# A wavelet mix in windows: edge products that read the block tiles in quarters, and a tail projected with stationary weights

## The diff under test

The edge products of windows 0, 1 and 2 read the 20 rows they need out of the tiles of windows 1, 2 and 3, each in another quarter of 32 partitions (0, 1 and 3). For this the coefficients of windows 2 and 3 stand in other orders, and the analysis and synthesis matrices are there in three orders. Only the edge of window 3 (the tail of the series) has no tile of its own. It is projected apart: one product with `w_sb` as the stationary side and the tail columns of the four pairs as the moving side, which leaves channels on the partitions; VectorE turns it with four transposes in blocks of 32x32 into quarter 2 of `tail_sb`; ScalarE makes the high part and GpSimd the low part. GpSimd no longer copies edge columns. The order on TensorE and VectorE is changed as shown, and the special bank order of the last group is gone.

```diff
-TILES = WINDOWS + 1
-EDGE = WINDOWS
+TAIL = WINDOWS
+TILE_ORDER = [0, 1, 2, TAIL, 3]
+TILES = len(TILE_ORDER)
+TAIL_QUAD = 2
...
+FIRST, REST = list(range(HALO_COLS)), list(range(HALO_COLS, WINDOW))
+OWN = [FIRST + REST, REST[0:QUAD] + FIRST + REST[QUAD:], REST + FIRST]
+ORDER_OF = [0, 0, 1, 2]
+AT = [0, WINDOW, WINDOW, 0]
+OWN_AT = [0, WINDOW, WINDOW + HALO_COLS, HALO_COLS]
+EDGE_QUAD = [0, 1, 3, TAIL_QUAD]
+EDGE_ROW = [0, 0, QUAD - HALO_COLS, 0]
...
-BANK[GROUPS - 1] = [0, 1, 1, 0, 1]
...
         def _(pool):
...
-                nc.gpsimd.tensor_tensor(edges_of(g, p)[:, 1, 0:HALO_COLS], halo, own, ALU.add)
-                nc.gpsimd.tensor_copy(edges_of(g, p)[:, 0, 0:HALO_COLS], coefs[:, WINDOW:WINDOW + HALO_COLS])
-                nc.gpsimd.tensor_copy(edges_of(g, p)[:, 2:4, 0:HALO_COLS], ...)
                 nc.gpsimd.tensor_tensor(own, halo, own, ALU.add).then_inc(seamed, 1)
+            def split_tail(turn, g):
+                pool.wait_ge(biased, (turn * GROUPS + g + 1) * WINDOWS)
+                pool.wait_ge(tail_hi_copied, turn * GROUPS + g + 1)
+                nc.gpsimd.tensor_tensor(tail_lo[tail_rows, :], tail_sb[tail_rows, :],
+                                        tail_hi[tail_rows, :].bitcast(fp32), ALU.subtract).then_inc(tail_lo_copied, 1)
+                pool.wait_ge(tail_lo_copied, turn * GROUPS + g + 1)
...
                         add_bias(turn, g, w)
+                        if w == WINDOWS - 1:
+                            split_tail(turn, g)
                         seam_ahead(w)
...
         def _(pe):
...
+            def project_tail(turn, g, first):
+                ps = wait_for_bank(turn, g, TILE_ORDER.index(TAIL), first)
+                at = (g % COEF_SETS) * PAIRS
+                nc.tensor.matmul(ps[:, 0:PAIRS * QUAD], w_sb[:, :],
+                                 coefs_sb[:, at:at + PAIRS, PART_COLS:PART_COLS + QUAD],
+                                 start=True, stop=True).then_inc(projected, 1)
...
             def synthesise_edges(turn, g):
-                group = turn * GROUPS + g
-                pe.wait_ge(lo_copied, group * TILES + TILES)
-                for step, (weight, moving) in enumerate(((edge_lo, proj_hi), (edge_hi, proj_lo), (edge_hi, proj_hi))):
+                pe.wait_ge(tail_lo_copied, turn * GROUPS + g + 1)
+                source_hi, source_lo = proj_hi[1:] + [tail_hi], proj_lo[1:] + [tail_lo]
+                for step, (weight, moving) in enumerate(((edge_lo, source_hi), (edge_hi, source_lo),
+                                                         (edge_hi, source_hi))):
                     for w in range(WINDOWS):
-                        quad = slice(w * QUAD, (w + 1) * QUAD)
-                        mm = nc.tensor.matmul(synth_ps[:, w, :], weight[quad, :], moving[EDGE][quad, :],
+                        rows = quad(EDGE_QUAD[w])
+                        mm = nc.tensor.matmul(synth_ps[:, w, :], weight[rows, :], moving[w][rows, :],
                                               start=False, stop=step == 2)
...
                     project(turn, g, 0, first)
-                    synthesise_behind(2)
+                    synthesise_behind(3)
                     analyse_ahead(0)
+                    edges_behind()
                     project(turn, g, 1, first)
-                    synthesise_behind(3)
                     analyse_ahead(1)
-                    edges_behind()
+                    synthesise(turn, g, 0, first)
                     project(turn, g, 2, first)
                     analyse_ahead(2)
-                    synthesise(turn, g, 0, first)
+                    synthesise(turn, g, 1, first)
+                    project_tail(turn, g, first)
                     project(turn, g, 3, first)
                     analyse_ahead(3)
-                    synthesise(turn, g, 1, first)
-                    project(turn, g, EDGE, first)
+                    synthesise(turn, g, 2, first)
...
+            def copy_tail_high(turn, g):
+                act.wait_ge(turned, turn * GROUPS + g + 1)
+                nc.scalar.activation(tail_hi[tail_rows, :], tail_sb[tail_rows, :], ACT.Copy).then_inc(tail_hi_copied, 1)
...
             def turn_of(turn, first=False):
                 for g in range(GROUPS):
...
+                    for w in range(WINDOWS):
+                        copy_high(turn, g, w, first)
+                    copy_tail_high(turn, g)
...
+            def turn_tail(turn, g, first):
+                group = turn * GROUPS + g
+                ps = proj_ps[BANK[g][TILE_ORDER.index(TAIL)]]
+                dve.wait_ge(projected, group * TILES + (TILE_ORDER.index(TAIL) + 1))
+                if not (first and g == 0):
+                    dve.wait_ge(tail_lo_copied, group)
+                for q in range(PAIR // QUAD):
+                    last = nc.vector.transpose(
+                        tail_sb[tail_rows, :].rearrange("k (p e) -> k p e", e=PAIR)[:, :, quad(q)],
+                        ps[quad(q), 0:PAIRS * QUAD].rearrange("e (p k) -> e p k", k=QUAD))
+                last.then_inc(turned, 1)
...
-                    edge_behind()
                     split_low(turn, g, 0)
                     scale_ahead(0)
+                    add_behind(0)
+                    add_behind(1)
                     split_low(turn, g, 1)
                     scale_ahead(1)
-                    add_behind(0)
-                    add_behind(1)
+                    add_behind(2)
+                    add_behind(3)
                     split_low(turn, g, 2)
                     scale_ahead(2)
-                    add_behind(2)
+                    turn_tail(turn, g, first)
                     split_low(turn, g, 3)
                     scale_ahead(3)
-                    add_behind(3)
```

More of the change, by code:

```diff
@@ L3 @@
 from contextlib import ExitStack
+import itertools
 import numpy as np
@@ L48 @@
                   np.float32)
+FIRST, REST = list(range(HALO_COLS)), list(range(HALO_COLS, WINDOW))
+OWN = [FIRST + REST, REST[0:QUAD] + FIRST + REST[QUAD:], REST + FIRST]
+ORDERS = len(OWN)
+ORDER_OF = [0, 0, 1, 2]
[3 more added lines that the diff above has]
+EDGE_ROW = [0, 0, QUAD - HALO_COLS, 0]
+SEAM_OWN = PART_COLS + OWN_AT[2] + QUAD
 def level_matrices(n):
@@ L99, in window_matrices, with tile_before, component_runs @@
         s[c, :] = synthesis[i][t0:t0 + WINDOW, CORE[i] + k]
+    halo = a[:, WINDOW:COLS]
+    a = [np.concatenate([a[:, 0:WINDOW], halo], 1)] + [np.concatenate([halo, a[:, OWN[v]]], 1) for v in (1, 2)]
     edge = np.zeros((WINDOWS, QUAD, WINDOW), np.float32)
-    edge[:, 0:HALO_COLS, :] = s[WINDOW:COLS, :]
-    return a, np.ascontiguousarray(s[0:WINDOW]), edge.reshape(WINDOWS * QUAD, WINDOW)
-BANK = [[(g + w) % 2 for w in range(TILES)] for g in range(GROUPS)]
-BANK[GROUPS - 1] = [0, 1, 1, 0, 1]
-def tile_before(g, w):
+    for w in range(WINDOWS):
+        edge[EDGE_QUAD[w], EDGE_ROW[w]:EDGE_ROW[w] + HALO_COLS, :] = s[WINDOW:COLS, :]
+    return (np.concatenate(a, 1), np.concatenate([s[OWN[v]] for v in range(ORDERS)], 1),
+            edge.reshape(WINDOWS * QUAD, WINDOW))
+BANK = [[(g + i) % 2 for i in range(TILES)] for g in range(GROUPS)]
+def tile_before(g, i):
     order = [b for banks in BANK for b in banks]
-    n = g * TILES + w
+    n = g * TILES + i
     back = 1
-    while order[(n - back) % len(order)] != order[n]:
+    while order[n - back] != order[n]:
         back += 1
-    return back
+    return (n - back) // TILES, TILE_ORDER[(n - back) % TILES]
+def component_runs(part):
+    of = [i for i, _ in column_layout()]
+    if part == 0:
+        cols = of[0:WINDOW] + of
+    else:
+        cols = of[WINDOW:COLS] + [of[c] for c in OWN[ORDER_OF[3]]] + [of[c] for c in OWN[ORDER_OF[2]]]
+    first = 0
+    for i, run in itertools.groupby(cols):
+        n = len(list(run))
+        yield first, n, i
+        first += n
 def wavelet_mix(nc, x, comp_w, w_t, bias, analysis_m, synthesis_m, edge_m, out):
@@ L142, in wavelet_mix @@
         x_sb = sb("x_sb", [WINDOW, WINDOWS, SLOTS * SLOT])
[L143 to L146, removed]
+        analysis_sb = sb("analysis_sb", [WINDOW, ORDERS, COLS])
+        synthesis_sb = sb("synthesis_sb", [WINDOW, ORDERS, WINDOW])
+        synthesis_hi = sb("synthesis_hi", [WINDOW, ORDERS, WINDOW], fp32r)
+        synthesis_lo = sb("synthesis_lo", [WINDOW, ORDERS, WINDOW], fp32r)
         edge_sb = sb("edge_sb", [WINDOWS * QUAD, WINDOW])
@@ L154, in wavelet_mix @@
         coefs_sb = sb("coefs_sb", [PAIR, COEF_SETS * PAIRS, PARTS * PART_COLS])
-        edge_cols = sb("edge_cols", [PAIR, COEF_SETS * PAIRS, WINDOWS, QUAD])
-        proj_hi = [sb(f"proj_hi{w}", [128, GROUP], fp32r) for w in range(TILES)]
-        proj_lo = [sb(f"proj_lo{w}", [128, GROUP], fp32r) for w in range(TILES)]
+        proj_hi = [sb(f"proj_hi{w}", [128, GROUP], fp32r) for w in range(WINDOWS)]
+        proj_lo = [sb(f"proj_lo{w}", [128, GROUP], fp32r) for w in range(WINDOWS)]
+        tail_sb = sb("tail_sb", [128, GROUP])
```

(122 more changed lines are left out.)

## What the kernel has to compute

```python
B, T, N, D = x.shape                       # 8, 512, 207, 64, float32
sig = x.transpose(0, 2, 3, 1).reshape(-1, T)
a, details = sig, []
for _ in range(3):                         # wavelet analysis, 8 taps, stride 2
    a, d = _dwt(a)
    details.append(d)
coeffs = [a] + details[::-1]
w = component_weights.reshape(4, D)
enh = [(c.reshape(-1, D, c.shape[-1]) * w[i][None, :, None]).reshape(-1, c.shape[-1])
       for i, c in enumerate(coeffs)]      # one weight for each component and channel
rec = enh[0]
for d in enh[1:]:                          # wavelet synthesis
    rec = _idwt(rec[:, :d.shape[-1]], d)
xr = rec[:, :T].reshape(B, N, D, T).transpose(0, 3, 1, 2)
return x + xr @ proj_w.T + proj_b
```

## Where the time went without the edit

| what | value |
|---|---|
| time, median of three | 2601.7 us |
| time of the profiled execution | 2602.04 us |
| its span | 2600.2 us |
| granted clock, mean | 0.998 |
| TensorE busy | 2573.3 us (99%) |
| weight loads busy | 2343.7 us (90%) |
| VectorE busy | 1798.5 us (69%) |
| GpSimd busy | 1613.6 us (62%) |
| ScalarE busy | 620.3 us (24%) |
| the chain that ended last | TensorE 99% |
| first load of analysis_sb (74 KB), issue to landing | 6.6 us |

### One profiled run, no edit

The page is one execution under the profiler, slowest core; times in us unless marked ns, Lnnn a source line. Parts: engine busy times, 40 slices in busy tenths (PEclk is TensorE's granted clock), DMA queues, the critical chain, the costliest instruction groups (busy, mean ns, idle before and its releaser), DMA issues.

```text
span 2600.2 us, 57626 instructions
## 1 busy us (share of the span) xinstructions
PE 2573.3 (99%) x19872; PEld 2343.7 (90%) x19872; DVE 1798.5 (69%) x2694; ACT 620.3 (24%) x1038; POOL 1613.6 (62%) x4185
## 2 busy tenths in 40 slices
PE   7999999999999999999999999999999999999998
PEld 7999999999999999999999999999999999999987
DVE  4777677767766776677667767776767676767666
ACT  1222222222222222222222222222222222222222
POOL 5666666666666666666666666666666666666655
PEclk9999999999999999999999999999999999999999
DMA  3444453353543444453353543444453353543433
GB/s 117 182 164 166 164 199 145 145 218 145 198 164 146 180 162 166 163 200 145 145 218 145 197 165 146 179 162 166 162 201 145 145 218 145 196 165 147 179 142 154
DMA packets 106163, 435.10 MB, mean 167 GB/s; under 512 B 6288, under 2 KB 7696, under 8 KB 106128
## 3 DMA queue, kind: packets, MB, share of 16 engines
q1 hardware_dynamic: 105232, 434.13, 44.2%
q10 hardware_dynamic: 896, 0.50, 0.1%
HBM read 217.56 MB, written 217.06 MB: 167 GB/s over the span
## 4 chain that ended last, share of the span: by engine, by line
PE 99%; DVE 0%; issue 0%; DMA 0%; POOL 0%; ACT 0%; DVEq 0%; ACTq 0%
PE proj_ps L349 37%; PE coefs_ps L328 32%; PE synth_ps L360 7%; PE synth_ps L358 7%; PE synth_ps L359 7%; PE synth_ps L369 7%; DMA comp_sb<-comp_w 0%; POOL scale_sb L267 0%; DVE coefs_sb L465 0%; DVE proj_lo L471 0%; DVE x_sb L479 0%; ACT proj_hi L448 0%; DVEq L132 0%; ACTq L426 0%; DVE edge_lo L520 0%
## 5 line engine op out<-in xcount | busy, mean ns | idle before, releaser
L471 DVE TENSOR_TENSOR proj_lo<-proj_ps,proj_hi 128x512 fp32r<-128x512 f32 x1035 | 715.9, 692 | 602.5 <-ACT proj_hi L448 602.5
L448 ACT ACTIVATE proj_hi<-proj_ps 128x512 fp32r<-128x512 f32 x1035 | 618.5, 598 | 1958.5 <-PE proj_ps L349 1958.5
L288 POOL TENSOR_TENSOR x_sb<-x_sb,bias_sb 128x512 f32<-128x512 f32 x828 | 1058.7, 1279 | 0.0
L328 PE MATMUL coefs_ps<-analysis_sb,x_sb 128*128 128x148 f32 x6624 | 974.6, 290 | 12.7 <-DMA analysis_sb<-analysis_m 8.6
L328 PEld LDWEIGHTS coefs_ps<-analysis_sb,x_sb 128*128 128x128 f32 x6624 | 910.5, 191 | 51.3 <-DMA analysis_sb<-analysis_m 8.6
L349 PEld LDWEIGHTS proj_ps<-w_sb,coefs_sb 128*128 128x128 f32 x6624 | 824.8, 192 | 99.8 <-issue 76.8
L349 PE MATMUL proj_ps<-w_sb,coefs_sb 128*128 128x128 f32 x6624 | 897.0, 278 | 3.9 <-DVE proj_lo L471 2.5
L278 POOL TENSOR_TENSOR edge_cols<-coefs_sb 128x20 f32<-128x20 f32 x828 | 186.9, 226 | 964.4 <-DVE coefs_sb L465 964.2
L465 DVE TENSOR_TENSOR coefs_sb<-coefs_ps,scale_sb 128x552 f32<-128x552 f32 x828 | 602.5, 728 | 151.1 <-PE coefs_ps L328 139.7
L479 DVE TENSOR_TENSOR x_sb<-synth_ps,x_sb 128x512 f32<-128x512 f32 x828 | 548.5, 683 | 39.5 <-PE synth_ps L369 35.2
L358 PE MATMUL synth_ps<-proj_hi,synthesis_lo 128*128 128x512 f32 x828 | 402.1, 486 | 0.0
(11 more groups left out here) (17 smaller groups left out, 291.2 us busy)
## 6 DMA issues: line engine op xcount, KB each, us to landing
out<-x_sb SPq DMA_DIRECT2D x184, 1152.0 KB, 6.4
x_sb<-x SPq DMA_DIRECT2D x182, 1152.0 KB, 11.3
x_sb<-x SPq DMA_DIRECT2D x1, 1024.0 KB, 8.8
x_sb<-x SPq DMA_DIRECT2D x1, 768.0 KB, 6.0
x_sb<-x SPq DMA_DIRECT2D x1, 512.0 KB, 4.1
bias_sb<-bias ACTq DMA_DIRECT2D x1, 256.0 KB, 6.1
analysis_sb<-analysis_m ACTq DMA_DIRECT2D x1, 74.0 KB, 6.6
synthesis_sb<-synthesis_m ACTq DMA_DIRECT2D x1, 64.0 KB, 6.2
```

Source lines behind the costliest of these rows:

```text
L288: nc.gpsimd.tensor_tensor(cols, cols, bias_sb[:, :], ALU.add).then_inc(biased, 1)
L328: mm = nc.tensor.matmul(coefs_ps[:, w // PART_WINDOWS, at:at + COLS], x_sb[:, w, local * PAIR:(local + 1) * PAIR], analysis_sb[:, :], star ...
L448: nc.scalar.activation(proj_hi[w][:, :], proj_ps[BANK[g][w]][:, :], ACT.Copy).then_inc(hi_copied, 1)
L471: nc.vector.tensor_tensor(proj_lo[w][:, :], proj_ps[BANK[g][w]][:, :], proj_hi[w][:, :].bitcast(fp32), ALU.subtract).then_inc(lo_copied, 1)
```

## A guess before measuring

The prediction took TensorE to bound the kernel, on the last-ending chain for 99% of the span. 2602 us, less 139 for removed projection work, plus 3 and a little stall, gave 2468 us; range 2452 to 2505.

## Timing with the edit

Run time went down by 5.3%.

The changed kernel takes 2463.2 us (median of 4 runs, 2463.0 to 2463.6) against 2601.8 us before: a ratio of 0.947, with a 95% interval of 0.9455 to 0.948. That is 138.6 us less. The profiled execution has a span of 2461.8 us at a granted clock of 0.999.

A forecast was written before the change was run, and what follows sets the result against it.

The forecast's parts named there:

- TensorE bounds, and what leaves it leaves the time: Whole kernel: TensorE holds 99% of the span; removing 0.67 us a group saves 139 us unless another engine becomes the limit.
- The edge products keep their cost: Edge products on TensorE: same number, shapes and four separate quarters, so their cost was left unchanged.
- Off TensorE nothing becomes the limit: Other engines, per group: VectorE stays near 9.1 us of 11.7, GpSimd gets lighter.
- The tail's low part: Tail's split before the edge products: done about 1.7 us before they want it.
- GpSimd got lighter: GpSimd: loses three small operations per pair and gains one of 512 columns.
- The price of a transpose: VectorE's four added transposes of 128 columns: 0.279 us by the nearest row, an estimated 1.1 us for four.
- a margin of about 0.2 us: Group's end: last scaling finishes about 0.2 us before the next group's first projection wants pair 3's coefficients.
- The strongest way to the other side: Group's end: transposes of 0.55 us delay the last scaling about 0.9 us, TensorE stalls 0.8 us a group, about 2630 us.
- The allowance of about 5 us: Added to the time: about 3 us for threefold analysis load and longer end, plus a little stall.
- the stall of 0 to 0.1 us a group: TensorE, each group: allowed waiting of 0 to 0.1 us, given the tight place at the group's end.

## Review

### Why the prediction was right, and the steps that were off in size

The main cause is TensorE's own work. The change takes eight projection instructions out of every group (the edge columns of four pairs, coefficients stationary) and puts two in (the tail columns of all four pairs as 128 moving columns against one stationary `w_sb`). Each holds the engine for 0.11 us at this place. The time from the first of these instructions to whatever follows them falls from 0.89 to 0.22 us, by 0.67 us, and 207 times that is 139 us; measured were 138.6 us, 2601.8 to 2463.2. A group, measured from its edge products to those of the next, falls from 12.39 to 11.71 us (median). It was shown from both sides. With the tail's product issued four times, and everything else of the change kept, the kernel took 2601.0 us. With three of the four pairs' edge projections left out of the old kernel, and nothing else changed, it took 2466.3 us. In that kernel the two instructions that were left have the coefficients stationary, and they too hold TensorE for 0.22 us: so the time comes from the six instructions that are gone. Making `w_sb` stationary is what lets two instructions do the work of all four pairs.

- TensorE bounds, and what leaves it leaves the time: held. It was on the chain that ended last for 99% before and for 98% after.
- The edge products keep their cost: held. From the first of them to the next projection it is 0.91 us in the changed kernel's timeline (1303.86 to 1304.77) and 0.90 us in the kernel before (1304.54 to 1305.44), and 0.90 us in the median of both, though the moving side now comes from four tiles. The Trainium skill, "TensorEngine Tiling (Array Packing)", Key Properties, says that different tiles can load and multiply in parallel and that a change of tiling mode drains the engine. The trace agrees with the first by starts 0.01 us apart; the eight analysis instructions behind a synthesis hold the engine for 1.10 us ahead of the edge products (1302.76 to 1303.86 in the changed kernel, and as long in the kernel before) and for 1.00 us ahead of a full-height projection (1300.84 to 1301.84 in the kernel before), which fits the second, but no run here isolates it.
- Off TensorE nothing becomes the limit: held, narrowly. VectorE was forecast at 9.1 us a group and has 9.16 (1896.4 / 207). The tail's low part was forecast to be ready 1.7 us ahead of the edge products and was ready 1.54 us ahead. GpSimd got lighter, and that brought nothing: with quarters and new order, but the tail projected with the coefficients stationary and GpSimd 399 us lighter than before, the kernel took 2603.2 us.
- The price of a transpose was forecast too low: 0.279 us was taken from a two-source operation on 128 columns, 0.313 us was measured, and four take 1.30 us where 1.1 us was estimated. It cost no time, since the last split waited for ScalarE until 0.16 us after the transposes (1311.85 to 1312.01) anyway. The Trainium skill, "VectorE: DVE Perf Modes", has a cycle table in its section on the errata of TRN2 from which a PSUM to SBUF operation of 128 columns would be an estimated 0.26 us ((120 + 128) / 0.96 GHz). The measured 0.313 us is longer and decides.
- The last scaling ends 2.16 us after the end of the last projection, and the next projection starts 1.71 us after that end: both measured just so (1311.18, 1313.34 and 1312.89). From these the prediction read a margin of about 0.2 us between the last scaling and the product that uses the coefficients of the fourth pair (pair 3), and that product does start 0.21 us after the scaling (median). But pair 3's coefficients are the stationary side, and their load starts only 0.10 us after the scaling; half of that could be used. With four more transposes in each group, 1.31 us in sequence, TensorE lost 1.12 us and the kernel took 2694.3 us. So the whole room for VectorE there was 0.19 us: 0.14 us of VectorE's wait for ScalarE, and 0.05 us behind the scaling.
- The strongest way to the other side, transposes of 0.55 us for 2630 us, was a real mechanism: twice the transposes, eight a group instead of four, brought it about and made the kernel slower than before. It did not come to pass because a transpose took 0.31 us.
- The allowance of about 5 us for a larger first load, a longer end and a little stall was not needed. The forecast of 2468 us lies that much too high. In the profiled executions the first projection started 0.2 us later than before, and from the last group's first projection to the end it took 0.8 us more (22.1 us instead of 21.2), with waits of 0.60, 0.71 and 0.37 us on TensorE. The groups between gave 139.5 us, and start and end took back about 1 us of it. Of the stall of 0 to 0.1 us a group nothing was there: the median group of 11.71 us is the forecast one.

What was not tried: the stationary weights with all four windows' edges projected apart. So it is open what the exchange of sides would bring without the quarters; the runs show only that the quarters bring nothing without the exchange.

### What to carry to other kernels

Where one engine is on the chain for 99%, price a change by the gap between starts that its instructions hold there, times the number of groups; order and load of the other engines count only where they make it wait. A product with few useful columns in its stationary side costs what a full one costs: with 128 coefficients stationary, of which only the tail's were used, the tail tile held TensorE for 0.89 us, like the tile of a whole window behind it. If several such products share one operand, make that one stationary and put the useful columns of the others side by side as the moving side. Before you put the turning work on an engine with idle time, look for the idle time at that very place: here it was 0.19 us of 2.6 us.

### What the runs showed of the hardware

A float32 transpose of 32 partitions by 128 columns from PSUM took 313 ns on VectorE, more than a two-source subtraction on 128x128 out of SBUF (279 ns). Fewer partitions saved next to nothing. In the kernel that reads the edges in quarters but projects the tail with the coefficients stationary, the same operations stand side by side out of PSUM: a copy over 32 partitions by 512 columns took 589 ns on ScalarE and one over 128 partitions 598 ns, and a subtraction on VectorE 689 and 692 ns. On GpSimd, a subtraction over 32 partitions by 512 columns took 1266 ns in the changed kernel and an addition over 128 partitions 1271 ns. What eight projection instructions hold TensorE for depends on what stands behind and ahead of them: in the changed kernel it was 0.81 us with a synthesis next, 0.89 us with an analysis next, and 1.00 us when the edge products stood just before (medians). A wait on a stationary operand is felt at its load: with the scaling of the fourth pair late, the load started 0.05 us after the scaling ended, and the product started with it.
